# Interaction products of a recommendation tower: two samples in one matmul for three of four tiles

### What does this kernel compute?

```python
e = jnp.stack([tbl_0[ids[:, 0]], ..., tbl_25[ids[:, 25]]], axis=1)
...
combined = jnp.concatenate([dense_features[:, None, :], sparse_features], axis=1)
interactions = jnp.einsum('bnd,bmd->bnm', combined, combined)
interactions_flat = interactions[:, _TRIU_I, _TRIU_J]
return jnp.concatenate([dense_features, interactions_flat], axis=1)
...
h = jnp.concatenate([z, r_dense_features], axis=1)
h = jnp.maximum(h @ W_top1 + b_top1, 0.0)
h = jnp.maximum(h @ W_top2 + b_top2, 0.0)
y = h @ W_top3
```

### Which lines change?

For tiles 0 to 2, two samples of a run of `xt` are the stationary operand together (2 x 32 columns, 27 and five of zeros) and the moving one (2 x 27 columns); the products between the two samples are computed and not read. A quarter has 16 matmuls into a bank of its own, and `xt` is padded from 27 to 32 slots. `pack` transposes the blocks in four instructions of 32 partitions, since the halves that are wanted alternate. Samples of these tiles stand in another order, so the dense columns and the output are taken in it. Groups and triangles are turned into one bank, `ps_turn`, in the order of `TURNS`. Products of tiles 1 and 2 stand ahead of layer 1 of the tile before, not between its parts; the upper half of layer 1's relu of tiles 0 to 2 moves from VectorE to ScalarE. Gathers from number 38 on wait for quarters of products, two for each. The last tile keeps its products.

```diff
+GATHERS_PER_QUARTER = 2
+WITH_QUARTERS_FROM = 38
...
-        xt = sb("xt", [P, B // RUN, N, RUN], F32)
+        xt = sb("xt", [P, B // RUN, NPAD, RUN], F32)
...
-        ps_rows = bank("ps_rows", 2)
-        ps_gram = bank("ps_gram", 2)
-        ps_z = bank("ps_z")
+        ps_turn = bank("ps_turn")
+        ps_gram = bank("ps_gram", QUARTERS)
...
-                    if issued >= GATHERS_AHEAD and (issued - GATHERS_AHEAD) % GATHERS_PER_LOOKUP == 0:
+                    if issued >= WITH_QUARTERS_FROM:
+                        pool.wait_ge(quarter_done, (issued - WITH_QUARTERS_FROM) // GATHERS_PER_QUARTER + 2)
+                    elif issued >= GATHERS_AHEAD and (issued - GATHERS_AHEAD) % GATHERS_PER_LOOKUP == 0:
...
-                for s in range(first, first + SPQ):
-                    for j in range(P // NPAD):
-                        b = t * P + j * NPAD + half * SPB + s
-                        x = xt[:, b // RUN, :, b % RUN]
-                        last = pe.matmul(ps_gram[j * NPAD:j * NPAD + N, half, s * N:(s + 1) * N], x, x,
-                                         start=True, stop=True)
+                for a in range(quarter * SPQ, (quarter + 1) * SPQ):
+                    for r in range(RUN):
+                        first = (t * P + 2 * RUN * a) // RUN
+                        pair = xt[:, first:first + 2, :, r]
+                        s = a % SPQ
+                        last = pe.matmul(ps_gram[2 * r * NPAD:2 * (r + 1) * NPAD, quarter, s * 2 * N:(s + 1) * 2 * N],
+                                         pair.rearrange("p i n -> p (i n)"), pair[:, :, 0:N], start=True, stop=True)
+                last.then_inc(quarter_done, 1)
...
-            gram(0, 0)
+            for quarter in range(QUARTERS):
+                gram(0, quarter)
             lookup(FIRST_HALF_UP_TO, [2, 3])
-            gram(0, 1)
+            turn_group(8)
             lookup(FIRST_HALF_UP_TO + 1, [0, 1])
-            gram(0, 2)
-            gram(0, 3)
+            turn_group(9)
             lookup(FIRST_HALF_UP_TO + 1, [2, 3])
-
-            turn_group(8)
             layer1_dense(0, 0)
             layer1_dense(0, 1)
+            gram(1, 0)
             turn_z(0)
-            turn_group(9)
-            gram(1, 0)
-            layer1_pairs(0, 0)
-            layer1_pairs(0, 1)
-            gram(1, 1)
...
+            for quarter in range(1, QUARTERS):
+                gram(1, quarter)
+
+            for m in range(M1):
+                layer1_pairs(0, m)
             layer2(0, 0)
-            gram(1, 3)
+            turn_group(10)
             layer2(0, 1)
+            turn_group(11)
             layer1_dense(1, 0)
             layer1_dense(1, 1)
-            turn_group(10)
             turn_z(1)
-            turn_group(11)
...
+            for quarter in range(QUARTERS):
+                gram(2, quarter)
+
+            for m in range(M1):
+                layer1_pairs(1, m)
...
-            dve.memset(ps_gram[:, :, 0:SPB * N], 0.0).then_inc(gram_zeroed, 1)
+            dve.memset(xt[:, 0:(TILES - 1) * P // RUN, N:NPAD, :], 0.0).then_inc(margin_zeroed, 1)
...
-                blocks = ps_gram[:, :, 0:SPB * N].rearrange("p k (s m) -> p m k s", m=N)
-                dve.transpose(zz[:, 0:N, :], blocks).then_inc(blocks_turned, 1)
+                if t < TILES - 1:
+                    for j in range(P // NPAD):
+                        part = slice(j * NPAD, (j + 1) * NPAD)
+                        blocks = ps_gram[part, :, 0:SPQ * 2 * N].rearrange("p k (s i m) -> p i m k s", i=2, m=N)
+                        turn = dve.transpose(zz[part, 0:N, :], blocks[:, j % 2])
+                else:
+                    blocks = ps_gram[:, 0:2, 0:SPB * N].rearrange("p k (s m) -> p m k s", m=N)
+                    turn = dve.transpose(zz[:, 0:N, :], blocks)
+                turn.then_inc(blocks_turned, 1)
```

More of the change, by code:

```diff
@@ L79 @@
 assert sum(AFTER_LOOKUP, []) == list(range(LOOKED_UP_BESIDE)) and len(AFTER_LOOKUP) == FIRST_HALF_UP_TO
-GROUPS_UP_TO = [sum(t <= tile for t, _, _ in GROUPS) for tile in range(TILES)]
+TURNS = [("rows", g) for g in range(LOOKED_UP_BESIDE + 2)] + [("z", 0), ("rows", 10), ("rows", 11), ("z", 1)]
+TURNS += [("rows", 12), ("z", 2), ("rows", 13), ("rows", 14), ("rows", 15)]
+assert sorted(TURNS) == [("rows", g) for g in range(len(GROUPS))] + [("z", t) for t in range(TILES - 1)]
+LAST_ROWS = [TURNS.index(("rows", max(g for g, (t, _, _) in enumerate(GROUPS) if t == tile))) for tile in range(TILES)]
 WARM_UP = 13
@@ L182, in build @@
         zeros_ready = sem("zeros_ready")
-        gram_zeroed = sem("gram_zeroed")
+        margin_zeroed = sem("margin_zeroed")
         w1d_summed = sem("w1d_summed")
@@ L191, in build @@
         lookup_copied = sem("lookup_copied")
-        group_turned = sem("group_turned")
-        group_copied = sem("group_copied")
-        gram_done = sem("gram_done")
+        turned = sem("turned")
+        turned_copied = sem("turned_copied")
+        quarter_done = sem("quarter_done")
         blocks_turned = sem("blocks_turned")
         triangle_packed = sem("triangle_packed")
-        z_turned = sem("z_turned")
-        z_copied = sem("z_copied")
         last_packed = sem("last_packed")
@@ L230, in h2_block, with y_row_in_order, in_order, dense_columns @@
             if t == TILES - 1:
-                return ps_rows[:, m, 0:P]
+                return ps_gram[:, 1 + m, 0:P]
             return ps_h2[:, 0, m * P:(m + 1) * P]
         def last_z(c):
-            return ps_gram[:, c - 1, 0:P] if c else ps_z[:, 0, 0:P]
+            return ps_gram[:, (c + 2) % QUARTERS, 0:P]
         def y_row(t):
             return ps_h2[NPAD * t:NPAD * t + 1, 0, H2:H2 + P]
+        def y_row_in_order(t):
+            if t == TILES - 1:
+                return y_row(t)
+            return y_row(t).rearrange("p (r i a) -> p r i a", i=2, r=RUN)
+        def in_order(t, columns):
+            if t == TILES - 1:
+                return columns
+            return columns.rearrange("p (a i r) -> p r i a", i=2, r=RUN)
+        def dense_columns(t):
+            return in_order(t, dense_sb[:, t * P:(t + 1) * P])
         def load_ids(queue, u):
@@ L299, in _ @@
                 if t >= ROWS_RING:
-                    pool.wait_ge(group_turned, g - ROWS_RING * len(GROUP_SIZES) + 1)
+                    pool.wait_ge(turned, TURNS.index(("rows", g - ROWS_RING * len(GROUP_SIZES))) + 1)
                 for k in range(first, first + n):
@@ L342, in turn_group @@
                 t, first, n = GROUPS[g]
-                if g >= 2:
-                    pe.wait_ge(group_copied, g - 1)
-                if g == 0:
+                place = TURNS.index(("rows", g))
+                if place:
+                    pe.wait_ge(turned_copied, place)
+                else:
                     pe.wait_ge(ident_landed, 16)
@@ L348, in turn_group @@
                 for slot in range(n):
-                    last = pe.transpose(ps_rows[:, g % 2, slot * P:(slot + 1) * P],
+                    last = pe.transpose(ps_turn[:, 0, slot * P:(slot + 1) * P],
                                         rows_sb[:, t % ROWS_RING, first + slot, :], ident)
-                last.then_inc(group_turned, 1)
+                last.then_inc(turned, 1)
             def gram(t, quarter):
-                half, first = divmod(quarter * SPQ, SPB)
                 if quarter == 0:
-                    pe.wait_ge(group_copied, GROUPS_UP_TO[t])
+                    pe.wait_ge(turned_copied, LAST_ROWS[t] + 1)
                     pe.wait_ge(lookup_copied, FIRST_HALF_UP_TO if t < TILES // 2 else len(LOOKUPS))
@@ L363, in gram, with last_gram @@
                         pe.wait_ge(dense_copied, 1)
-                        pe.wait_ge(gram_zeroed, 1)
+                        pe.wait_ge(margin_zeroed, 1)
                     else:
                         pe.wait_ge(blocks_turned, t)
+                for a in range(quarter * SPQ, (quarter + 1) * SPQ):
[6 more added lines that the diff above has]
+                last.then_inc(quarter_done, 1)
+            def last_gram(quarter):
+                t = TILES - 1
+                half, first = divmod(quarter * SPQ, SPB)
+                if quarter == 0:
+                    pe.wait_ge(turned_copied, LAST_ROWS[t] + 1)
+                    pe.wait_ge(blocks_turned, t)
                 for s in range(first, first + SPQ):
@@ L369, in gram @@
                         b = t * P + j * NPAD + half * SPB + s
-                        x = xt[:, b // RUN, :, b % RUN]
+                        x = xt[:, b // RUN, 0:N, b % RUN]
                         last = pe.matmul(ps_gram[j * NPAD:j * NPAD + N, half, s * N:(s + 1) * N], x, x,
                                          start=True, stop=True)
-                if quarter == QUARTERS - 1:
-                    last.then_inc(gram_done, 1)
+                last.then_inc(quarter_done, 1)
             def turn_z(t):
                 pe.wait_ge(triangle_packed, t + 1)
-                if t:
```

(115 more changed lines are left out.)

### What did one profiled run look like?

The page is one execution under the profiler, slowest core; times in us unless marked ns, Lnnn a source line. Parts: engine busy times, 40 slices in busy tenths (PEclk is TensorE's granted clock), DMA queues, the critical chain, the costliest instruction groups (busy, mean ns, idle before and its releaser), DMA issues.

```text
span 102.3 us, 3474 instructions
## 1 busy us (share of the span) xinstructions
PE 93.8 (92%) x1525; PEld 77.9 (76%) x1525; DVE 52.8 (52%) x116; ACT 48.4 (47%) x82; POOL 60.5 (59%) x66
## 2 busy tenths in 40 slices
PE   5999997999999999999996999996999899479990
PEld 2358765688888888899886889895899798477870
DVE  4699999999999799734000700280024302025200
ACT  2844998499399299284210342025200734005251
POOL 1587777777777777767777777777777700000000
PEclk9999999999999999999999999999999999999999
DMA  2999999999999999511122222212222110000000
GB/s 59 270 304 256 259 271 256 267 259 259 254 272 246 291 326 371 165 45 43 51 67 53 67 53 62 56 54 56 53 58 58 51 26 0 6 6 6 0 0 1
DMA packets 5365, 13.46 MB, mean 131 GB/s; under 512 B 1731, under 2 KB 1991, under 8 KB 5222
## 3 DMA queue, kind: packets, MB, share of 16 engines
q1 hardware_dynamic: 3260, 9.11, 32.4%
q0 software_dynamic: 1920, 3.94, 15.0%
q10 hardware_dynamic: 170, 0.18, 0.9%
HBM read 13.23 MB, written 0.00 MB: 129 GB/s over the span
## 4 chain that ended last, share of the span: by engine, by line
PE 73%; DVE 8%; DMA 7%; issue 4%; ACT 4%; SPq 1%
PE ps_a L334 33%; PE ps_gram L371 12%; PE ps_a L420 9%; PE ps_rows L349 6%; PE ps_h L434 5%; DMA table_sb<-tbl 5%; DVE onehot L560 4%; PE ps_a L410 3%; PE ps_a L397 3%; DMA idrow<-ids_by_table 2%; PE ps_rows L447 2%; DVE part_sb L569 2%; ACT xt L659 2%; DVE table_sb L587 1%; ACT part_sb L631 1%
## 5 line engine op out<-in xcount | busy, mean ns | idle before, releaser
L307 POOL DMA_INDIRECT rows_sb<-tbl,ids_sb x60 | 60.1, 1002 | 20.5 <-issue 17.1
L334 PE MATMUL ps_a<-onehot,part_sb 125*128 125x512 f32 (+1 forms) x208 | 44.9, 367 | 0.6 <-DVE part_sb L569 0.5
L334 PEld LDWEIGHTS ps_a<-onehot,part_sb 125*128 125x128 f32 x208 | 34.6, 190 | 7.7 <-DVE part_sb L569 1.7
L560 DVE TENSOR_SCALAR onehot<-idrow,row_id 125x1024 fp32r<-125x1024 int16 (+1 forms) x42 | 27.9, 715 | 1.8 <-DMA idrow<-ids_by_table 1.3
L371 PE MATMUL ps_gram<-xt 128*27 128x27 f32 x1024 | 12.8, 194 | 3.8 <-issue 2.9
L569 DVE TENSOR_TENSOR part_sb<-table_sb,part_sb 125x512 fp32r<-125x512 f32 x22 | 14.4, 677 | 2.3 <-ACT part_sb L631 2.3
L371 PEld LDWEIGHTS ps_gram<-xt 128*27 128x27 f32 x1024 | 10.8, 108 | 6.3 <-issue 3.3
L652 ACT COPY xt<-ps_a 128x512 f32<-128x512 f32 (+1 forms) x13 | 7.5, 576 | 16.1 <-PE ps_a L334 16.0
L587 DVE STREAM_TRANSPOSE table_sb<-ps_gram 128x864 f32<-128x864 f32 x4 | 4.3, 1083 | 19.1 <-PE ps_gram L371 19.1
L631 ACT CAST part_sb<-table_sb 125x1024 fp32r<-125x1024 f32 (+1 forms) x12 | 11.6, 977 | 3.2 <-DMA table_sb<-tbl 3.2
L608 DVE TENSOR_SCALAR table_sb<-ps_a,columns_sb 128x128 f32<-128x128 f32 x8 | 2.4, 347 | 20.0 <-PE ps_a L420 16.9
(11 more groups left out here) (35 smaller groups left out, 44.1 us busy)
## 6 DMA issues: line engine op xcount, KB each, us to landing
table_sb<-tbl SPq DMA_DIRECT2D x11, 448.0 KB
idrow<-ids_by_table SPq DMA_DIRECT2D x5, 256.0 KB, 7.0
w_sb<-w SPq DMA_DIRECT2D x1, 1280.0 KB, 9.1
rows_sb<-tbl,ids_sb POOLq DMA_INDIRECT x60, 4.9
table_sb<-tbl SPq DMA_DIRECT2D x10, 52.0 KB
w_sb<-w SPq DMA_DIRECT2D x1, 512.0 KB, 9.1
dense_sb<-dense_by_column SPq DMA_DIRECT2D x1, 256.0 KB, 8.8
idrow<-ids_by_table ACTq DMA_DIRECT2D x1, 128.0 KB, 2.5
```

The lines of the kernel that those rows point to most:

```text
L307: pool.indirect_dma_start(rows_sb[:, t % ROWS_RING, k, :], None, tables[f], bass.IndirectOffsetOnAxis(ids_sb[:, t, f:f + 1], 0),).then_inc ...
L334: last = pe.matmul(ps_a[:, i % 2, a:b], parts_sb[part][:, w, c * D:(c + 1) * D], unit_onehot(u, c)[:, member, a:b], start=(part == HIGH an ...
L560: dve.tensor_scalar(unit_onehot(u, c), idrow[0:VP, w, 0:n, :], row_id[0:VP, first + c:first + c + 1], None, ALU.is_equal).then_inc(onehot_ ...
```

### How fast was the old version?

| | us |
|---|---|
| median of 3 runs | 105.94 (105.08 to 106.62) |
| the profiled execution: its own time | 104.14 |
| its span | 102.3 |
| TensorE matmuls busy | 93.8 (92% of the span) |
| VectorE busy | 52.8 (52%) |
| ScalarE busy | 48.4 (47%) |
| GpSimd busy | 60.5 (59%) |

### What was predicted before the run?

It took TensorE to bound the kernel where the change acts, with gathers limiting the gain: the last turn moves from 85.69 to about 83.4 us, so 105.9 - 2.3 = 103.6, taken as 103.4 us, range 101.3 to 105.7.

### What happened to the run time?

The kernel now needs 3.7% more time.

| | before | after |
|---|---|---|
| median of 10 runs | 105.87 us (104.17 to 107.12) | 108.99 us (107.98 to 111.16) |
| ratio, 95% interval | | 1.0372 [1.0308, 1.0435] |
| span of the profiled execution | 102.3 us | 106.8 us |
| TensorE matmuls busy | 93.8 us | 98.0 us |
| VectorE busy | 52.8 us | 61.5 us |

The changed kernel is slower by 3.7% by the ratio, and by 3.1 us or 2.9% between the medians. Executions fall into a quicker and a slower state, and every ratio given with an interval compares quicker ones only, while the medians take all of them. These are lines of the page after, in the same columns as the lines of the page before.

What follows compares the result with a forecast made beforehand.

Steps and rivals of the forecast that it cites:

- The expected gain: Products of tiles 0 to 2: 1.3 us less in each tile, 3.9 us of TensorE work in all.
- the count: Products of tiles 0 to 2: 1024 matmuls before, 64 a quarter; after the change 16 a quarter.
- The 141 ns: Time taken for each f32 matmul of 128 by 128 columns, from eight spanning 1.13 us; scaled down for the new products.
- The step of 30 ns: Products of tiles 0 to 2: some 30 ns a matmul if two column groups work side by side, 1.9 us a tile.
- the sum: Whole kernel: 105.9 - 2.3 = 103.6 us, taken as 103.4 since fewer instructions may shorten the hole in issue.
- a few tenths: Cost in us of one bank for all turns and both relus on ScalarE, taken together.
- The fourfold transposes: VectorE, products to turned triangle: 4 x 1.08 us in place of 1.08, hidden narrowly behind about 6.5 us of other work.
- The wait on quarters: GpSimd gathers waiting for quarters of products: claimed not to bind, as those are done earlier; no size given.
- The limit that gathers would set on the gain: Last gather issued at 80.8 us, landing at 83.3; last turn moves from 85.69 only to about 83.4, not 81.8.
- The prediction's way to a slower kernel: Products: halves don't overlap, loads show, 70 ns each, 4.5 us a tile, transposes on the path: 109 us; slower 0.09.

### Why was the prediction wrong?

It forecast 103.4 us in a range to 105.7 and gave slower a chance of 0.09; the kernel takes 108.99 us against 105.87, a ratio of 1.037. The expected gain wasn't there: the products of three tiles became 2.6 us longer where they were to become 3.9 us shorter. The rest of TensorE's work and its idle time became 2.4 us shorter, so that what was measured as slower is two added costs: dense columns read with a stride (2.7 us, the main cause) and waits for the single bank (0.95 us).

**The products: the step that failed is the count.** The prediction read 64 records a quarter as 64 matmuls and gave the change 16. A record is one pass, and an f32 matmul has two: 1024 records for 512 samples. The 141 ns that it scaled down was also that of a pass, so the price was that of a pass and the count that of matmuls. So a quarter had 32 matmuls, and now 16 matmuls are 32 passes. The step of 30 ns that it estimated for two column groups side by side came out, at 31 ns, but partly by luck: it was scaled down from wide matmuls by their columns, and with 27 moving columns in place of 54 the pass still took 31 ns. With the right count the estimate would have been 128 x 30 ns = 3.8 us a tile, longer than the 3.2 us before, and it would have turned the sum round. Multiplying the size of the loops in the source (8 samples by 4 groups) against the count in the list shows the factor at once.

**Why a pass became 2.5 times as long** (12.5 to 31 ns). A pass is one record, half of an f32 matmul. Half the moving columns left it at 31 ns. Half the stationary columns brought it to 27.5 ns. The same half-width matmuls with their outputs spread over all four column groups brought it to 15 ns. So neither width sets it by itself: passes in different column groups run side by side, and the change, by taking two samples in one matmul of 64 columns, left two groups at work in place of four. Samples per unit of time didn't grow: a sample took 31 ns where it had taken 25 (two passes of 12.5 ns). What within a group takes the 50 to 62 ns for a pass was not separated. The Trainium skill, TensorE: Matmul & The Clock Gate, The mechanism (of Part 3), says that each 32x32 tile of the array can hold its own weights and compute its own slice of the output, so that tiles overlap. The step of 15 ns in four groups and 27.5 ns in two agrees. The Trainium skill, TensorE: Matmul & The Clock Gate, Back-to-back issue gap, gives an issue floor of about 25 ns for 1 to 64 moving columns. Passes of 27 and 54 moving columns at 12.5 and 15 ns in this case go below it, so it doesn't hold across several column groups.

**The dense products: missing from the sum.** To put dense features in the new order of samples, layer 1 reads every fourth column, 16 bytes apart. Its eight passes a tile went from 0.9 to 1.0 us to 1.8 to 2.0 us, +2.8 us in three tiles, all on the path. With these columns read contiguously, everything else kept, the blocks went back by 2.71 us and the ratio from 1.037 to 1.015 (interval 0.998 to 1.033). The description of the change named this reorder, and the prediction priced it at nothing. The Trainium skill, SBUF — State Buffer, Door 1, says that SBUF has 16-byte lines and that each access that goes to a new line pays. The measured doubling at a step of 16 bytes agrees. The products read with a step of 8 bytes in both kernels; whether that costs anything was not tried.

**The single bank: "a few tenths", both relus on ScalarE included, was 0.95 us for the bank alone**, and it came earlier than the prediction looked, among the lookups. Each turned group waits until ScalarE has copied the one before, which it does behind casts and one-hots. From the first turn to the first products it was 26.46 us before and 27.41 us after; with two banks for the first eight groups it was 26.44 us again. The first products start 1.16 us later than before in all; the other 0.21 us lie ahead of the first turn, whose start differed between single executions, and their cause stays open. What the relus cost was not measured.

**What held.** The fourfold transposes (4.36 us) stayed hidden, with 1.3 to 2.2 us to spare. The wait on quarters did hold the gathers once, for 2.02 us, against the prediction, but the last rows were there before they were asked for. The limit that gathers would set on the gain was never reached by the changed kernel; when half-width products went to all four column groups and took 15 ns a pass, it did show, as a wait of 1.97 us for one gathered group.

**A figure met by luck.** The prediction's way to a slower kernel ended at 109 us, and 108.99 was measured, but not that way: it had two column groups that don't overlap, a tile of 4.5 us and transposes on the path. The groups did overlap (31 ns a pass), a tile took 4.0 us because of the second passes, and the transposes stayed hidden.

**What the new order gave.** With products issued in one piece, not in quarters between layers, layer 1's pairs, layer 2 and the turns took 1.6 us less and idle time fell by 0.8 us; that the order is the reason was not tested. That pays almost exactly for the longer products: with both the strided dense columns and the single bank taken back, the kernel ran at 1.0031 [0.9972, 1.009] of the time before. So those two are what made it slower.

### What carries over to other kernels?

Compare the count of records in the profile with the count of matmuls in the source before pricing a change, since an f32 matmul may have two. Packing two small problems into one wider matmul brought nothing where narrow ones already ran side by side in separate column groups: count the groups at work before and after. When a change reorders data, look for every other operand that must follow the new order, and price its strided read.

### What was not expected of the hardware?

- A moving operand that reads f32 columns 16 bytes apart took 225 ns a pass of 128 by 128 (1.80 us for eight) where contiguous ones took 111 ns (0.89 us).
- With 64 stationary columns, 27 or 54 moving columns took the same 31 ns a pass.
- Passes of 32 stationary and 54 moving columns took 15 ns each with outputs in four column groups and 27.5 ns with outputs in two.
- In the execution with 27 moving columns the granted clock fell from 1.00 to 0.50 (from 2.4 to 1.2 GHz) at about 62 us, during the second tile, though TensorE had been busy without a gap since 59.08 us, with dense products, products and a turn. It fell once more near 100 us, behind the hole in issue of the last products. In the profiles of the kernel before, of the changed one and of the other experiments it was 1.00 on average; other executions of both kernels had 0.984. With one execution it stays open whether the narrower products bring the fall about.
